# Attention 0 in four softmax steps of 512 columns a tile, with a third projection bank

### What does this kernel compute?

```
q = (draft_hidden @ Wq.T).reshape(bsz, draft_len, H, HD)
q = _rms_norm(q, q_norm_w).transpose(0, 2, 1, 3)
kv_in = jnp.concatenate([context_hidden, draft_hidden], axis=1)
k = (kv_in @ Wk.T).reshape(bsz, total_len, KVH, HD)
v = (kv_in @ Wv.T).reshape(bsz, total_len, KVH, HD).transpose(0, 2, 1, 3)
k = _rms_norm(k, k_norm_w).transpose(0, 2, 1, 3)
q = _rope(q, draft_position_ids)
k = _rope(k, full_position_ids)
scores = jnp.einsum('bhqd,bhkd->bhqk', q, k) * SCALE
probs = jax.nn.softmax(scores, axis=-1)
attn = jnp.einsum('bhqk,bhkd->bhqd', probs, v)
return attn @ Wo.T
```

### Which lines change?

Softmax takes four steps w of 512 columns (four pairs of heads by 128 keys) instead of eight of 256; step w is sequence w // 2 and half w % 2 of the heads. The exponentials are written back to the scores' bank in PSUM, and VectorE's scaling reads them there and writes E. The second bank for the turned probabilities becomes a third bank for projections, so the blocks go over three banks. Each step of GpSimd's low part is 512 columns wide, from two f32 copies instead of four. The order of the work on every engine is written out anew around the four steps.

```diff
-    BANK = dict(k0=0, k1=1, q0=0, q1=1, q2=0, q3=1, v0=0, v1=1, tq2=0, tq3=1, tk0=2, tq0=2, tq1=2, tk1=2)
+    BANK = dict(k0=0, k1=1, q0=2, q1=0, q2=1, q3=2, v0=0, v1=1, tq2=2, tq3=0, tk0=3, tq0=3, tq1=3, tk1=3)
...
-        attn32 = sb("attn32_0", [P, 4, GROUP, S])
+        attn32 = sb("attn32_0", [P, 2, 2 * GROUP, S])
...
-        turnB = [ps("turnB0"), ps("turnB1")]
+        turnB = ps("turnB")
...
+            def low_out(p, w):
+                pool.wait_ge(ac_out, this(4, p, w + 1))
+                part = slice(2 * GROUP * (w % 2), 2 * GROUP * (w % 2 + 1))
+                pool.tensor_tensor(attnT[1][:, part, w // 2, :], attn32[:, w % 2, :, :], attnT[0][:, part, w // 2, :],
                                    ALU.subtract).then_inc(po_lo, 1)
...
-                for u in range(8):
-                    if t is not None and u < 2:
-                        finish_k(t, u)
-                    if t is not None and 2 <= u < 6:
-                        add_q(t, u - 2)
-                    if t is not None and u in (4, 6):
-                        rms_q(t, (u - 4) // 2)
-                    if p is not None and u >= 1:
-
-                        low_out(p, u - 1)
-                if p is not None:
-                    low_out(p, 7)
+                if t is not None:
+                    finish_k(t, 0)
+                if p is not None:
+                    low_out(p, 0)
+                if t is not None:
+                    finish_k(t, 1)
+                    add_q(t, 0)
+                if p is not None:
+                    low_out(p, 1)
+                if t is not None:
+                    add_q(t, 1)
+                    add_q(t, 2)
+                if p is not None:
+                    low_out(p, 2)
+                if t is not None:
+                    rms_q(t, 0)
+                    add_q(t, 3)
+                if p is not None:
+                    low_out(p, 3)
+                if t is not None:
+                    rms_q(t, 1)
...
+            def scores(p, w):
+                b = w // 2
+                if w < 2:
+
+                    pe.wait_ge(ac_turn, this(6, p, TURN["tq1" if w == 0 else "tq3"]))
+
+                pe.wait_ge(dv_norm, this(8, p, 2 * w - 2) if w >= 2 else last(8, p, 2 * w + 6))
+                for m in range(PAIRS):
...
+            def turn_P(p, w):
+                pe.wait_ge(dv_norm, this(8, p, 2 * w + 2))
+                pe.wait_ge(ac_PT, this(4, p, w) if w >= 1 else last(4, p, 4))
+                for m in range(PAIRS):
+                    i = pe.transpose(turnB[:, m * P:(m + 1) * P], E[:, w % 2, m, :], ident[:, :])
                 i.then_inc(pe_PT, 1)
...
 TensorE, one iteration from the output projection on:
+                if p is not None:
+                    turn_P(p, 0)
+                    scores(p, 2)
+                if t is not None:
+                    project(t, "k0")
+                if p is not None:
+                    weigh_v(p, 0, c)
+                if t is not None:
+                    project(t, "k1")
+                if c is not None:
+                    y_turn(c, t)
+
+                if p is not None:
+                    turn_P(p, 1)
+                    scores(p, 3)
...
                     turn(t, "tq2")
                     scores(t, 0)
...
 VectorE:
+            def normalize(p, w):
+                dve.wait_ge(ac_exp, this(4, p, w + 1))
+                dve.reciprocal(er[:, w % 2, :], es[:, w % 2, :]).then_inc(dv_norm, 1)
+                dve.wait_ge(dv_norm, this(8, p, 2 * w + 1))
+
+                dve.wait_ge(pe_PT, this(4, p, w - 1) if w >= 2 else last(4, p, 3 + w))
+                dve.tensor_tensor(E[:, w % 2, :, :], score[w % 2][:, :].rearrange("p (m k) -> p m k", m=PAIRS),
+                                  er[:, w % 2, :].unsqueeze(2).broadcast_to([P, PAIRS, P]),
+                                  ALU.mult).then_inc(dv_norm, 1)
...
-                if p is not None:
-                    normalize(p, 1)
                 if c is not None:
                     residual(c)
...
+                if p is not None:
+                    normalize(p, 1)
+                    maximum(p, 2)
+                if t is not None:
+                    rope(t, 0)
...
 ScalarE:
+            def exponentials(p, w):
+
+                act.wait_ge(dv_max, this(8, p, 2 * w + 2))
+                for m in range(PAIRS):
+                    part, pair = score[w % 2][:, m * P:(m + 1) * P], PAIRS * (w % 2) + m
+                    i = act.activation(part, part, ACT.Exp, bias=nb[:, w % 2, m:m + 1],
+                                       scale=rqT[:, w // 2, pair:pair + 1], accum_out=es[:, w % 2, m:m + 1])
                 i.then_inc(ac_exp, 1)
...
+                if t is not None:
+                    high_x(t)
+                if p is not None:
                     exponentials(p, 1)
...
+                    turned_P(p, 0)
+                    exponentials(p, 2)
+                    turned_out(p, 0)
+                if t is not None:
+                    squares(t, 0)
```

More of the change, by code:

```diff
@@ L175, in attention0 @@
     USE = {name: n + 1 for n, name in enumerate(USES)}
-    BANK = dict(k0=0, k1=1, q0=0, q1=1, q2=0, q3=1, v0=0, v1=1, tq2=0, tq3=1, tk0=2, tq0=2, tq1=2, tk1=2)
+    BANK = dict(k0=0, k1=1, q0=2, q1=0, q2=1, q3=2, v0=0, v1=1, tq2=2, tq3=0, tk0=3, tq0=3, tq1=3, tk1=3)
+    STEPS = 4
+    PAIRS = 4
     TURN = {name: n + 1 for n, name in enumerate(u for u in USES if u[0] == "t")}
@@ L214, in attention0 @@
         v = sb("v0", [P, NB, KV0 * HD0])
[L215 to L220, removed]
-        attn32 = sb("attn32_0", [P, 4, GROUP, S])
+        E = sb("E0", [P, 2, PAIRS, P])
+        PT = sb("PT0", [P, 2, PAIRS, P])
+        mx = sb("mx0", [P, 2, PAIRS])
+        nb = sb("nb0", [P, 2, PAIRS])
+        es = sb("es0", [P, 2, PAIRS])
+        er = sb("er0", [P, 2, PAIRS])
+        attn32 = sb("attn32_0", [P, 2, 2 * GROUP, S])
         attnT = [sb(f"attnT0_{h}", [P, H0, NB, S], F16) for h in ("hi", "lo")]
@@ L231, in attention0 @@
         eps_ln = sb("eps_ln0", [P, 1])
-        proj = [ps("proj0"), ps("proj1")]
+        proj = [ps("proj0"), ps("proj1"), ps("proj2")]
         turnA = ps("turnA")
@@ L345, in _ @@
             pool.memset(eps_ln[:, :], EPS_LN).then_inc(po_const, 1)
-            for s, n in ((po_y, 2), (po_rstd, 2), (po_clo, 1), (po_tab, 6), (po_add, 8), (po_r, 8), (po_lo, 8)):
+            for s, n in ((po_y, 2), (po_rstd, 2), (po_clo, 1), (po_tab, 6), (po_add, 8), (po_r, 8), (po_lo, 4)):
                 pool.sem_inc(s, n)
@@ L454, in _ @@
         def _(pe):
-            for s, n in ((pe_xT, 1), (pe_proj, 14), (pe_rq, 1), (pe_score, 8), (pe_PT, 8), (pe_out, 9), (pe_yT, 1), (pe_gate, 1)):
+            for s, n in ((pe_xT, 1), (pe_proj, 14), (pe_rq, 1), (pe_score, 4), (pe_PT, 4), (pe_out, 5), (pe_yT, 1), (pe_gate, 1)):
                 pe.sem_inc(s, n)
@@ L486, in wait_bank @@
                         pe.wait_ge(dv_gate, this(1, c, 1))
+                elif n == 0 and before[0] == "v":
+                    pe.wait_ge(ac_v, last(2, t, int(before[1]) + 1))
                 elif n == 0:
@@ L531, in move_rq, with weigh_v @@
                 i.then_inc(pe_rq, 1)
[L533 to L542, removed]
+            def scores(p, w):
[4 more added lines that the diff above has]
+                for m in range(PAIRS):
+                    h = 2 * PAIRS * (w % 2) + 2 * m
+                    i = pe.matmul(score[w % 2][:, m * P:(m + 1) * P], qT[:, b, h:h + 2, :], kT[:, b, h // GROUP, :],
                                   start=True, stop=True)
                 i.then_inc(pe_score, 1)
[L546 to L550, removed]
+            def turn_P(p, w):
[3 more added lines that the diff above has]
+                    i = pe.transpose(turnB[:, m * P:(m + 1) * P], E[:, w % 2, m, :], ident[:, :])
                 i.then_inc(pe_PT, 1)
[L553 to L556, removed]
+            def weigh_v(p, w, c):
+                b = w // 2
+                pe.wait_ge(ac_PT, this(4, p, w + 1))
+                if w == 0:
                     if c is not None:
@@ L561, in weigh_v @@
                 else:
-                    pe.wait_ge(ac_out, this(8, p, u))
-                pe.matmul(outp[:, 0:256], v[:, b, g * HD0:(g + 1) * HD0], PT[:, u % 2, :, :], start=True,
-                          stop=True).then_inc(pe_out, 1)
+                    pe.wait_ge(ac_out, this(4, p, w))
+                for k in range(2):
+                    g = 2 * (w % 2) + k
+                    i = pe.matmul(outp[:, k * 256:(k + 1) * 256], v[:, b, g * HD0:(g + 1) * HD0],
+                                  PT[:, w % 2, 2 * k:2 * k + 2, :], start=True, stop=True)
+                i.then_inc(pe_out, 1)
             def out_projection(p, heads):
-                pe.wait_ge(ac_out, this(8, p, 8))
-                pe.wait_ge(po_lo, this(8, p, 6 if heads[-1] < 2 * GROUP else 8))
+                pe.wait_ge(ac_out, this(4, p, 4))
+                pe.wait_ge(po_lo, this(4, p, 3 if heads[-1] < 2 * GROUP else 4))
```

(167 more changed lines are left out.)

### What did one profiled run look like?

One profiled execution on the slowest core, in us unless ns is written; L12 is line 12 of the kernel. 1 busy time (PEld: TensorE's weight loads), 2 busy tenths in 40 slices (PEclk: granted clock), 3 DMA queues, 4 the chain that ended last, 5 costly groups with the idle time before them and its releaser, 6 DMA issues. The chain is left out here.

```text
span 2250.1 us, 50818 instructions
## 1 busy us (share of the span) xinstructions
PE 1798.0 (80%) x13270; PEld 1271.3 (57%) x13271; DVE 1525.4 (68%) x3299; ACT 1199.1 (53%) x3675; POOL 1346.0 (60%) x1788
## 2 busy tenths in 40 slices
PE   0499999999999999999925899999827777777399
PEld 0266666666666666666614455555515565565276
DVE  9478778777877787787658344444438888887533
ACT  5377777777777777777763222222214444444133
POOL 5587788778777877887654111111138888887000
PEclk9999999999999999999965999999969999999599
DMA  4200000000000000000042111111131111110011
GB/s 137 95 16 26 24 15 26 26 20 19 26 26 13 26 26 25 13 26 26 10 154 73 42 50 49 49 51 49 45 68 38 43 41 37 44 40 24 7 37 37
DMA packets 107204, 89.82 MB, mean 40 GB/s; under 512 B 50464, under 2 KB 97568, under 8 KB 107168
## 3 DMA queue, kind: packets, MB, share of 16 engines
q1 hardware_dynamic: 100640, 71.54, 11.0%
q0 software_dynamic: 6528, 17.83, 2.9%
HBM read 67.31 MB, written 22.02 MB: 40 GB/s over the span
## 5 line engine op out<-in xcount | busy, mean ns | idle before, releaser
L841 ACT ACTIVATE E<-score,nb,rqT 128x128 f32<-128x128 f32 x512 | 231.1, 460 | 94.1 <-DVE nb L699 90.0
L1141 POOL DMA_INDIRECT e_rows<-y,e_now x72 | 68.3, 948 | 344.5 <-DVE e_now L1275 344.2
L707 DVE TENSOR_TENSOR E<-E,er 128x256 f32<-128x256 f32 x256 | 188.0, 734 | 8.8
L394 POOL TENSOR_TENSOR q<-q 128x512 f32<-128x512 f32 x128 | 174.0, 1360 | 23.2 <-DVE q L676 23.2
L412 POOL TENSOR_TENSOR attnT_lo<-attn,attnT_hi 128x256 f16<-128x256 f32 x256 | 174.7, 693 | 11.5 <-ACT attn L860 11.5
L563 PE MATMUL outp<-PT,v 128*128 128x256 f32 x512 | 160.1, 394 | 8.4 <-ACT PT L850 4.8
L692 DVE TENSOR_REDUCE mx<-score 128x2 f32<-128x256 f32 x256 | 106.3, 415 | 84.6 <-PE score L542 84.6
L550 PE MATMUL turnB<-ident,E 128*128 128x128 f32 x512 | 106.9, 291 | 70.8 <-DVE E L707 70.8
L542 PE MATMUL score<-kT,qT 128*128 128x128 f32 x1024 | 159.9, 279 | 0.0
L1254 ACT ACTIVATE e_iThi<-e_turn_i 128x512 f16<-128x512 f32 x72 | 43.0, 597 | 217.9 <-PE e_turn_i L1199 217.9
L1284 DVE TENSOR_TENSOR e_iTlo<-e_turn_i,e_iThi 128x512 f16<-128x512 f32 x72 | 49.8, 692 | 158.8 <-ACT e_iThi L1254 158.8
(11 more groups left out here) (319 smaller groups left out, 6245.3 us busy)
## 6 DMA issues: line engine op xcount, KB each, us to landing
sorted<-e_result SPq DMA_DIRECT2D x72, 128.0 KB, 1.7
split_b_stage<-in_e_w SPq DMA_DIRECT2D x16, 512.0 KB, 4.2
a_ctx<-in_ctxT SPq DMA_DIRECT2D x64, 128.0 KB, 2.4
raw<-rope_tables SPq DMA_DIRECT2D x192, 32.0 KB, 2.0
rope_tables<-table SPq DMA_DIRECT2D x4, 1024.0 KB, 6.0
xt<-in_x SPq DMA_DIRECT2D x32, 128.0 KB, 2.2
ctx<-in_ctxT SPq DMA_DIRECT2D x32, 128.0 KB, 2.1
xres<-in_x SPq DMA_DIRECT2D x32, 128.0 KB, 2.1
```

The lines of the kernel that those rows point to most:

```text
L394: pool.tensor_tensor(q1[:, part], q1[:, part], q2[:, part], ALU.add).then_inc(po_add, 1)
L707: dve.tensor_tensor(E[:, u % 2, :, :], E[:, u % 2, :, :], er[:, u % 2, :].unsqueeze(2).broadcast_to([P, 2, P]), ALU.mult).then_inc(dv_norm, 1)
L841: i = act.activation(E[:, u % 2, m, :], score[u % 2][:, m * P:(m + 1) * P], ACT.Exp, bias=nb[:, u % 2, m:m + 1], scale=rqT[:, b, 2 * g + m ...
```

### How long did it take before?

| | |
|---|---|
| time, median of 3 runs | 2252.16 us (2251.28 to 2252.21) |
| span of the profiled execution | 2250.1 us |
| granted TensorE clock, mean over the span | 0.940 |
| busy over the span: PE, DVE, ACT, POOL | 80%, 68%, 53%, 60% |
| attention 0 | about 66 to 1110 us of the span |
| busy from 66 to 1110 us: PE, DVE, ACT, POOL | 946.55, 791.12, 760.94, 833.77 us of 1044 |
| one exponential of 128 columns, mean | 460 ns |
| one low part of the output, 256 columns, mean | 693 ns |

### What happened to the run time?

The edit cost 3.8% of the run time.

The changed kernel takes 2336.11 us (median of 4; 2335.81 to 2340.95) against 2252.18 us of the kernel before beside it: ratio 1.0377, 95% interval 1.0362 to 1.0391. It is slower by 84 us, more than the 51 us forecast and just above the range. Its profiled span is 2333.5 us against 2250.1. From the first tile's move_rq to the last one's, 31 tiles apart, 104.3 to 1190.7 us went by; before it was 104.9 to 1110.6 us. A tile takes 35.05 us in the mean instead of 32.44, so some 80 us of the 84 came in attention 0 and 3 us behind it.

What follows compares the result with a forecast made beforehand. The prediction took GpSimd to become the bound in attention 0: 10.0 + 23.3 + 1.4 = 34.7 us a tile, 34.1 with less contention, against 32.5. Over 31 tiles that adds 50 to 68 us: 2303 us, range 2255 to 2332.

Steps and rivals of the forecast that it cites:

- TensorE's waits for E: In attention 0, TensorE's waits on VectorE's E, 2.2 us a tile, were forecast mostly to go.
- about 30.5 us if only this counted: Length of an attention 0 tile, from 32.5 us, if only the removed VectorE work and waits for E counted.
- GpSimd's chain becomes the bound: In attention 0, GpSimd's work from rope 0 to the second RMS power limits the tile, which gains 1.6 to 2.2 us.
- 20.9 + 1.9 + 1.3 - 0.75 = 23.3 us: GpSimd, rope 0 to second RMS power: old length, plus low parts, plus first k square's wait, less the wait for q.
- The wait for the first k squares: GpSimd waits about 1.3 us because ScalarE's first k square comes behind a turned output and four exponentials.
- the wait for q: A wait of 0.75 us in GpSimd's work between rope 0 and the second RMS power, forecast to go.
- a general allowance for less contention: Lowers the forecast for an attention 0 tile from 34.7 to 34.1 us.
- 50 to 68: Forecast loss in us over 31 tiles of attention 0, each longer by 1.6 to 2.2 us.
- the sum 10.0 + 23.3 + 1.4 us: Attention 0 tile: start to rope 0's end, GpSimd to the second RMS power, then move_rq and scores; 34.7 us.
- The strongest way to the other side: GpSimd's work slides under its waits, TensorE stays the bound, 2.2 us a tile mostly won: 2200 us; faster had chance 0.21.
- The rival, that ScalarE's coarser steps make the loss through the router's wait for the turned y,: Posed with the experiments: TensorE's 1.47 us wait ahead of the router makes the loss; removing it gives 2290 us or less.

### Why was the prediction right in its direction and too small?

The main cause of the slowdown is the place of the second RMS power in GpSimd's order: the change puts it behind all four low parts of the attention's output, and TensorE can't begin the next tile before it. With that power put ahead of the last two low parts, and nothing else changed, the kernel took 2212.0 us instead of 2336.1, faster than the kernel before (2250.4 beside it). Most of the loss is not the longer chain itself but TensorE's slower clock behind the wait that it makes: some 55 of the 84 us.

- **That TensorE's waits for E go: right.** They took 6.7 us in three tiles and are gone. The guess that a tile would fall to about 30.5 us if only this counted was not put to the test: with the power moved forward a tile of the changed kernel takes 31.08 us (from 522.55 to 553.63 us on GpSimd), but GpSimd's chain still closes it, and TensorE still waits 1.49 us at the router and 0.54 us before move_rq.
- **That GpSimd's chain becomes the bound: right.** The forecast for a tile was the end of rope 0 (VectorE's rotation of the first k block) at 10.0 us, then GpSimd's chain from there to the second RMS power, then 1.4 us from the power to the next tile. In a tile at the full clock these are 10.15 us (524.33 to 534.48), 21.73 us (501.20 to 522.93) and 1.40 us (522.93 to 524.33), 33.28 us in all.
- **The size of the chain: too long by 1.6 us.** It was put at 20.9 + 1.9 + 1.3 - 0.75 = 23.3 us. The wait for the first k squares was 1.11 us and the wait for q went, as forecast. But the four low parts take 1.11 us each from start to start, 4.45 us, against 3.36 us of the five that stood ahead of the power before: 1.1 us more, not 1.9, since one of 512 columns costs less than two of 256. And the sums of q and the finishing of k became 0.7 us shorter in all; the forecast had only a general allowance for less contention. At the full clock the chain alone would make the kernel some 26 us slower ((33.28 - 32.44) x 31), not 50 to 68.
- **The step that failed: the sum 10.0 + 23.3 + 1.4 us had no term for the clock.** It took every duration at TensorE's full clock. The new wait before move_rq, 2.3 us in which TensorE does nothing, is followed in 28 of 30 tiles by a granted clock of 0.50. It falls on the scores and output products, which lie on the chain from the power to the next rope 0: from the power to the next tile's start 2.46 us instead of 1.40, from there to the end of rope 0 10.68 us instead of 10.15. That makes 34.87 us of a 33.28 us tile; where the clock stays low for longer a tile takes up to 36.4 us, and the mean over the stage is 35.05. So the clock cost (35.05 - 33.28) x 31 = 55 of the 84 us. With eight needless products put into the wait, the clock no longer fell there and the kernel took 2280.9 us, 55 us less. The two errors, a chain too long and no clock, partly cancelled; that the forecast came as near as it did is luck in that. The Trainium skill (TensorE: Matmul & The Clock Gate, "HAM oscillation — how this bites in real kernels") says that a wait between bursts of matmuls lets the clock gate fall back, so that each next burst starts slow. The trace agrees in the fall and the slow start, with the clock at 0.50 behind 2.27 us of waiting. But the Trainium skill tells it there of longer waits, and its rule would let a gap of 2.27 us pass; in this the measurement decides.
- **The strongest way to the other side, 2200 us with GpSimd's work under its waits and TensorE still the bound, did not come.** The 2212 us with the other order show that nearly this much lay in the change, but not in that way: the two low parts of 1.11 us each, moved behind the power, delay nothing there, yet GpSimd's chain, now 19.53 us, still sets the tile (10.16 + 19.53 + 1.39 = 31.08 us).
- **The rival, that ScalarE's coarser steps make the loss through the router's wait for the turned y,** is ruled out from both sides: with that wait removed the kernel took 2332.0 us, within the changed kernel's own interval, and with the power moved forward it ran at 2212 us although the wait stayed.
- The wrong order suffices without the wide steps: in the kernel before, the second power put behind all eight low parts made 2298.6 us of 2250.4. There the power also waits 1.06 us for ScalarE's copy of the last turned output, so that not all of the loss is GpSimd's own work.

What stays open is how much of the 38 us that the better order wins over the kernel before comes from the third bank and how much from the wide steps; that was not tried.

### What carries over to other kernels?

When work on an in-order engine is merged into fewer, larger pieces, look at what then stands in front of the one result that another engine waits for at the seam of two iterations; pieces that are needed only later belong behind it. And cost a new wait of TensorE twice: for what it adds to the iteration at the full clock, and for the matmuls behind it if the clock falls; here the first was some 26 us and the second 55.

### What did the runs show of the hardware?

The length of a wait alone did not tell whether TensorE's clock fell behind it. Of the 31 waits of some 2.27 us at the end of a tile of the changed kernel, 29 had a granted clock of 0.50 behind them, and two had not, the one before 522.99 us among them. With the router's wait taken away, 2.27 us there still brought 0.51 behind it (524.8 to 528.0 us). Of the 31 waits of 1.42 us at the same place, in the kernel before with its second power made late, two brought a fall (0.51 from 443.4 to 446.7 us). The router's waits of 1.49 us, in the middle of the tile, brought it in 16 of 30 tiles where the wait before move_rq was filled with needless products, and in six of 30 where the power was moved forward (0.50 from 437.4 to 439.8 us there). The kernel before has five waits of 0.2 to 0.6 us in most tiles, and its clock's mean from 150 to 1050 us is 1.00.

VectorE's scaling of E took 424 to 1384 ns for 256 columns when both its inputs were in SBUF, and 690 to 692 ns, every time, for 512 columns when it read the scores from PSUM. The Trainium skill (SBUF — State Buffer, "Who interferes with whom") says that a VectorE instruction with two SBUF inputs contends with a GpSimd instruction that reads SBUF, and that one with a single SBUF input, outside VectorE's two-port modes, does not. By that rule the trace agrees, in this spread: in the kernel before, the scaling at 507.05 us took 1.38 us beside a GpSimd sum of k (506.88 to 508.14), the one at 517.84 took 0.42 beside a power of 128x8 (517.67 to 519.31). That the sharing is the cause was not tested alone. GpSimd's sums of q went from 1360 to 1273 ns in the mean in the same change.
